# Cross-attention with a gated residual: gate and context laid out with tokens on partitions and 512 weight columns moving

### What is the reference?

```python
B, N, D, M, E = 16, 112, 512, 375, 256        # tokens, width, memory rows, memory width
p = memory @ W_mem.T                          # never formed: W_mem is folded into the queries and after attention
scores = x @ p.T / sqrt(D)
attn = softmax(scores)                        # per batch: 112 x 375
c = attn @ p                                  # memory context, 112 x 512
gate = sigmoid(concat(x, c) @ W_gate.T + b_gate)
f = x + gate * c
out = f * rsqrt(mean(f * f) + 1e-6) * norm_w
```

### Which lines change?

The gate's logits and the context are computed for tiles of 128 tokens on the partitions: x and aT are the stationary operands, and 512 columns of weights move. There are 14 such tiles. Because the features now lie along the free dimension, the bias is added by VectorE from a row broadcast to all partitions, the mean square comes from the accumulator of ScalarE's square, and Pool takes the root with two operations on one column (`pow`); the last tile's root stays on ScalarE. The matmul with 1/D and Pool's sums and output multiplies are gone, and the splitting of x_lo moves from Pool to VectorE (x_hi of groups 2 and 3 from Pool to ScalarE). x is also loaded in token order (`xn`). The loops over groups become unrolled slots, one for each batch i, in which tables say which tile is begun (logits from x), which is finished, and when the queries of a group are computed. Each of the 14 tiles is finished as soon as its batches are attended.

```diff
+FINISHED = {i: i - 2 if i < 9 else i - 3 for i in range(2, B) if i != 9}
+BEGUN = {2: 1, 3: 2, 4: 3, 5: 4, 6: 5, 8: 6, 9: 7, 10: 8, 12: 9, 13: 10, 14: 11, 15: 12}
+QUERIES = {3: 1, 7: 2, 11: 3}
+SPLITS = {2: [(1, 2), (1, 3)], 3: [(2, 0)], 4: [(2, 1)], 5: [(2, 2)], 6: [(2, 3)],
+          7: [(3, 0)], 8: [(3, 1)], 9: [(3, 2)], 10: [(3, 3)]}
...
+        xn = wg[:, 0:XN]
+        gate = wg[:, KD:KD + 2]
+        squares = wg[:, KD + 2]
+        wg2_hi, wg2_lo = x_hi[:, :, 2 * NG:2 * NG + D], x_lo[:, :, 2 * NG:2 * NG + D]
...
+            def queries(g):
+                pe.wait_ge(x_lo_ok[g], KD)
+                pe.wait_ge(ww_lo_ok, KE)
+                pe.wait_ge(q_ready, KE * g)
+                at = slice(g * NG, (g + 1) * NG)
+                for e in range(KE):
+                    for k in range(KD):
+                        mm = three(p_q[e][:, 0:NG], wq_hi[:, k, e * P:(e + 1) * P], wq_lo[:, k, e * P:(e + 1) * P],
+                                   x_hi[:, k, at], x_lo[:, k, at], k == 0, k == KD - 1)
+                    mm.then_inc(q_made, 1)
...
-            def logits_from_x(g, c, ks=range(KD)):
+            def logits_from_x(t, ks=range(KD)):
+                if t >= 2 and 0 in ks:
+                    pe.wait_ge(biased, t - 1)
+                at = slice(t * P, (t + 1) * P)
                 for k in ks:
-                    three(p_logit[c % 2][:, 0:NG], wg_hi[:, k, c * P:(c + 1) * P],
-                          wg_lo[:, k, c * P:(c + 1) * P], x_hi[:, g, k], x_lo[:, g, k], k == 0, False)
-            def logits_from_a(g, c, par):
-                for e in range(KE):
-                    mm = three(p_logit[c % 2][:, 0:NG], ww_hi[:, e, c * P:(c + 1) * P],
-                               ww_lo[:, e, c * P:(c + 1) * P], aT_hi[:, par, e], aT_lo[:, par, e],
+                    pe.wait_ge(wg_lo_ok, k + 1)
+                    three(p_logit[t % 2][:, :], x_hi[:, k, at], x_lo[:, k, at], wg_hi[:, k], wg_lo[:, k], k == 0, False)
+            def logits_from_a(t):
+                pe.wait_ge(ww_lo_ok, KE)
+                pe.wait_ge(aT_ready, batches_of(t))
+                at = slice(t % HALF * P, t % HALF * P + P)
+                for e in range(KE):
+                    mm = three(p_logit[t % 2][:, :], aT_hi[:, e, at], aT_lo[:, e, at], ww_hi[:, e], ww_lo[:, e],
                                False, e == KE - 1)
                 mm.then_inc(logit_made, 1)
-            def context(g, c, par, into=None, rows=ALL):
-                into = into or p_ctx[c % 2]
-                for e in range(KE):
-                    mm = three(into[:, rows], wc_hi[:, e, c * P:(c + 1) * P], wc_lo[:, e, c * P:(c + 1) * P],
-                               aT_hi[:, par, e, rows], aT_lo[:, par, e, rows], e == 0, e == KE - 1)
+            def context(t, into=p_ctx, cols=slice(0, D)):
+                at = slice(t % HALF * P, t % HALF * P + P)
+                for e in range(KE):
+                    mm = three(into[:, cols], aT_hi[:, e, at], aT_lo[:, e, at], wc_hi[:, e, cols], wc_lo[:, e, cols],
+                               e == 0, e == KE - 1)
                 mm.then_inc(ctx_made, 1)
...
-            def mean_square(g):
-                pe.matmul(p_scores[:, 0:NG], mean_of[:, :], sq_sum[:, :], start=True, stop=True).then_inc(mean_made, 1)
-            pe.wait_ge(mean_of_ok, 1)
...
+            attend(1)
+            for i in range(2, B):
+                if i in QUERIES:
+                    queries(QUERIES[i])
+                if i in BEGUN:
+                    logits_from_x(BEGUN[i])
+                transpose_probs(i)
+                if i in FINISHED:
+                    t = FINISHED[i]
+                    logits_from_a(t)
+                    if t == 0:
+                        pe.wait_ge(wc_lo_ok, KE)
+                    else:
+                        pe.wait_ge(gated, t)
+                    context(t)
+                if i + 1 < B:
+                    score(i + 1)
+                attend(i)
+            logits_from_x(T - 1)
+            logits_from_a(T - 1)
+            pe.wait_ge(gated, T - 1)
+            context(T - 1, p_ctx, COLS[0])
+            context(T - 1, p_q[0], COLS[1])
...
+            def tanh(t):
+                act.wait_ge(biased, t + 1)
+                nc.scalar.activation(gate[:, t % 2], gate[:, t % 2], ACT.Tanh, scale=0.5).then_inc(tanh_made, 1)
+            def square(t):
+                act.wait_ge(fused, t + 1)
+                nc.scalar.activation(squares[:, :], xn[:, t % XN], ACT.Square, accum_out=sq_sum[:, t:t + 1])\
+                    .then_inc(sq_made, 1)
...
+            for i in range(2, B):
+                for g, k in SPLITS.get(i, []):
+                    high_x(g, k)
+                if 4 <= i + 2 < B:
+                    high_memory(i + 2)
+                if i in QUERIES:
+                    read_q(QUERIES[i])
+                if i in FINISHED:
+                    tanh(FINISHED[i])
+                if i + 1 < B:
+                    exponentials(i + 1)
+                high_a(i)
+                if i in FINISHED:
+                    square(FINISHED[i])
+            last = T - 1
+            tanh(last)
             nc.scalar.preload_act_table_set("natural_log_exp_and_others")
-            for h, rows in enumerate(HALVES):
-                square(G - 1, KD - 1, h, rows)
-            for h, rows in enumerate(HALVES):
-                root(G + h, p_mean_last[h], rows)
+            for h, cols in enumerate(COLS):
+                act.wait_ge(fused, last + h + 1)
+                nc.scalar.activation(squares[:, cols], xn[:, last % XN, cols], ACT.Square,
+                                     accum_out=sq_sum[:, last + h:last + h + 1]).then_inc(sq_made, 1)
+            act.wait_ge(first_sum_ok, 1)
+            act.wait_ge(sq_made, T + 1)
+            nc.scalar.activation(rstd[:, last:], sq_sum[:, last + 1:], ACT.Ln, scale=1.0 / D,
+                                 bias=mean[:, last:]).then_inc(log_made, 1)
+            act.wait_ge(log_made, 1)
+            nc.scalar.activation(rstd[:, last:], rstd[:, last:], ACT.Exp, scale=-0.5).then_inc(rstd_made, 1)
+            act.wait_ge(rstd_made, T)
+            act.wait_ge(weighted_ok, 1)
+            nc.scalar.activation(xn[:, last % XN, COLS[0]], weighted[:, :], ACT.Copy, scale=rstd[:, last:])\
+                .then_inc(out_left, 1)
+            act.wait_ge(out_left, 1)
+            nc.scalar.dma_start(outN[last, :, COLS[0]], xn[:, last % XN, COLS[0]]).then_inc(stored[last % XN], 16)
...
+            def add_bias(t):
+                dve.wait_ge(logit_made, t + 1)
+                nc.vector.tensor_tensor(gate[:, t % 2], p_logit[t % 2][:, :], bias, ALU.add).then_inc(biased, 1)
+            def gate_context(t, h=0, into=p_ctx, cols=slice(0, D)):
+                dve.wait_ge(tanh_made, t + 1)
+                dve.wait_ge(ctx_made, t + h + 1)
+                nc.vector.scalar_tensor_tensor(out=gate[:, t % 2, cols], in0=gate[:, t % 2, cols], scalar=1.0,
+                                               in1=into[:, cols], op0=ALU.add, op1=ALU.mult).then_inc(gated, 1)
+            def fuse(t, h=0, cols=slice(0, D)):
                 if not h:
-                    dve.wait_ge(tanh_made, KD * g + c + 1)
-                dve.wait_ge(ctx_made, KD * g + c + h + 1)
-                nc.vector.scalar_tensor_tensor(out=gated[:, c % 2, rows], in0=gated[:, c % 2, rows], scalar=1.0,
-                                               in1=p_ctx[(c + h) % 2][:, rows], op0=ALU.add, op1=ALU.mult)\
-                    .then_inc(gated_made, 1)
-            def fuse(g, c, h=0, rows=ALL):
-                dve.wait_ge(gated_made, KD * g + c + h + 1)
-                nc.vector.tensor_tensor(x[:, g, c, rows], x[:, g, c, rows], gated[:, c % 2, rows], ALU.add)\
-                    .then_inc(fused_made, 1)
-            def output(g, c, rows=ALL):
-                nc.vector.scalar_tensor_tensor(out=x[:, g, c, rows], in0=x[:, g, c, rows],
-                                               scalar=bw[:, KD + c:KD + c + 1], in1=rstd[:, rows],
-                                               op0=ALU.mult, op1=ALU.mult).then_inc(out_made, 1)
...
+            dve.wait_ge(ld_rows, 16)
+            for i in range(2, B):
+                normalise(i)
+                if i == 2:
+                    low_x(1, 0)
+                    low_x(1, 1)
+                for g, k in SPLITS.get(i, []):
+                    low_x(g, k)
+                if 4 <= i + 2 < B:
+                    low_memory(i + 2)
+                read_probsT(i)
+                if i in QUERIES:
+                    low_q(QUERIES[i])
+                if i - 1 in FINISHED:
+                    output(FINISHED[i - 1])
+                if i in FINISHED:
+                    add_bias(FINISHED[i])
+                    gate_context(FINISHED[i])
+                    fuse(FINISHED[i])
+                if i + 1 < B:
+                    neg_row_max(i + 1)
+                low_a(i)
+            last = T - 1
+            output(last - 1)
```

(255 more changed lines are left out.)

502 lines of the change are left out of this document (170 added, 332 removed).

### What does the profiler show before the change?

How to read it: one execution, slowest core, us unless ns; L and a number is a source line. 1 busy time by engine, 2 the same in 40 slices (tenths; PEclk the granted TensorE clock), 3 DMA queues, 4 the chain that set the end, 5 groups by cost and what they waited for, 6 DMA issues and landing times.

```text
span 174.9 us, 2641 instructions
## 1 busy us (share of the span) xinstructions
PE 157.8 (90%) x880; PEld 143.8 (82%) x880; DVE 101.5 (58%) x192; ACT 82.1 (47%) x152; POOL 37.1 (21%) x30
## 2 busy tenths in 40 slices
PE   7897999966999999990999999999999999999940
PEld 7676899955999999880999999899999999899920
DVE  1659996765865435499554546286756443732253
ACT  3676982326445225760164314575634225642370
POOL 1000019950002022394001020230002102302230
PEclk9999999999999999999699999999999999999996
DMA  5899999902540502000424220205580000050006
GB/s 145 265 402 346 335 404 420 395 11 93 181 172 6 178 4 90 0 0 17 166 86 175 76 102 0 90 0 178 210 298 0 0 0 0 0 212 0 4 0 210
DMA packets 9735, 23.04 MB, mean 132 GB/s; under 512 B 1152, under 2 KB 4736, under 8 KB 9600
## 3 DMA queue, kind: packets, MB, share of 16 engines
q1 hardware_dynamic: 9728, 22.95, 36.7%
HBM read 19.27 MB, written 3.67 MB: 131 GB/s over the span
## 4 chain that ended last, share of the span: by engine, by line
PE 77%; DVE 6%; issue 4%; ACT 4%; DMA 4%; SPq 2%; DVEq 0%; ACTq 0%
PE p_logit L206 12%; PE p_logit L207 12%; PE p_logit L208 12%; PE p_aT L245 11%; PE p_ctx L206 4%; PE p_ctx L208 4%; PE p_ctx L207 4%; DMA mem_t<-memT 4%; PE p_scores L206 3%; DVE wc_lo L636 3%; PE p_scores L208 3%; PE p_scores L207 3%; PE p_probsT L234 2%; DVE q_lo L557 2%; DVE x L586 1%
## 5 line engine op out<-in xcount | busy, mean ns | idle before, releaser
L206 PE MATMUL p_logit<-x_hi,wg_hi 128*128 (+1 forms) x64 | 24.8, 388 | 0.0
L207 PE MATMUL p_logit<-x_hi,wg_lo 128*128 (+1 forms) x64 | 23.8, 372 | 0.0
L208 PE MATMUL p_logit<-x_lo,wg_hi 128*128 (+1 forms) x64 | 23.6, 369 | 0.0
L245 PEld LDWEIGHTS p_aT<-wq,mem_n 128*128 128x128 f32 x168 | 20.6, 191 | 0.5
L245 PE MATMUL p_aT<-wq,mem_n 128*128 128x112 f32 x168 | 20.8, 273 | 0.0
L532 DVE TENSOR_TENSOR mem_t_lo<-mem_t,mem_t_hi 128x752 fp32r<-128x752 f32 x16 | 18.8, 1173 | 3.4 <-ACT mem_t_hi L414 3.4
L432 ACT ACTIVATE wg<-x 128x448 f32 (+2 forms) x17 | 9.4, 557 | 24.1 <-DVE x L581 24.1
L395 ACT ACTIVATE probs<-p_scores,neg_max 112x375 f32<-112x375 f32 x13 | 7.4, 573 | 26.0 <-DVE neg_max L536 26.0
L574 DVE SCALAR_TENSOR_TENSOR wg<-wg,p_ctx 128x448 f32<-128x448 f32 (+1 forms) x17 | 10.0, 590 | 16.0 <-PE p_ctx L208 11.2
L708 POOL TENSOR_TENSOR wg<-wg 128x448 f32<-128x448 f32 x7 | 8.1, 1153 | 39.4 <-ACT wg L432 39.4
L206 PE MATMUL p_scores<-mem_t_hi,q_hi 128*112 128x376 f32 x26 | 9.6, 368 | 7.0 <-DVE q_lo L557 7.0
(11 more groups left out here) (145 smaller groups left out, 355.4 us busy)
## 6 DMA issues: line engine op xcount, KB each, us to landing
mem_n<-memN SPq DMA_DIRECT2D x16, 384.0 KB, 3.7
mem_t<-memT SPq DMA_DIRECT2D x16, 376.0 KB, 3.5
outT<-x SPq DMA_DIRECT2D x16, 224.0 KB, 2.3
x<-xT SPq DMA_DIRECT2D x3, 896.0 KB, 11.1
wg<-w_gateT SPq DMA_DIRECT2D x1, 1024.0 KB, 9.6
x<-xT SPq DMA_DIRECT2D x4, 224.0 KB, 4.0
wg<-w_gateT SPq DMA_DIRECT2D x1, 768.0 KB, 7.8
wq<-w_mem SPq DMA_DIRECT2D x4, 128.0 KB, 3.5
```

Of the source, the lines that this page charges most:

```text
L206: pe.matmul(out, w_hi, m_hi, start=first, stop=False)
L207: pe.matmul(out, w_lo, m_hi, start=False, stop=False)
L208: return pe.matmul(out, w_hi, m_lo, start=False, stop=last)
L245: mm = pe.matmul(into[:, e * N:(e + 1) * N], mem_n[0:MROWS[t], j, t * E + e * P:t * E + (e + 1) * P], probsT[0:MROWS[t], j % 2, t * N:(t + ...
```

### How long did it take before?

| | us |
|---|---|
| median of 3 runs (range) | 176.81 (176.73 to 177.77) |
| span of the profiled execution | 174.9 |
| TensorE busy, weight loads busy | 157.8 (90%), 143.8 (82%) |
| VectorE busy | 101.5 (58%) |
| ScalarE busy | 82.1 (47%) |
| Pool busy | 37.1 (21%) |
| TensorE busy from 90 to 160 us | 70.0 of 70.0 |
| start of the last issued gate matmul; end of the span | 164.6; 174.9 |

### What happened to the run time?

The kernel now needs 21.3% more time.

| | us |
|---|---|
| median of 4 runs (range) | 214.65 (213.91 to 215.68) |
| before, same comparison | 176.82 (176.73 to 177.77) |
| ratio to before | 1.213, 95% interval 1.209 to 1.217 |
| span of the profiled execution | 213.9 |

The kernel is 37.8 us slower. The forecast was 169.5 us. The page of the changed kernel: busy times, granted clock by fortieths of the span, then the chain that ended last by engine and by line.

What follows compares the result with a forecast made beforehand. The prediction took TensorE to bound the kernel, busy 157.8 of 174.9 us. Gains of 11.5 us led to 165.3, and about 4 us given back in VectorE-bound slots made 169.5 us (before: 176.81), range 162 to 177.

Steps and rivals of the forecast that it cites:

- its account of a slot: Middle slots: VectorE's strictly ordered work of 6.7 us plus waits made about 8.8 us, against 8.2 us of TensorE work.
- The slower case that the prediction named: Ten slots: VectorE waits do not overlap, 1.5 us more each, plus 5; about 180 us; slower by over 1% 0.09.
- The round trip with 4 us to give back: Some ten slots bound by VectorE's 8.8 us against TensorE's 8.2, each losing roughly 0.4 us, 4 us in all.
- The layout term: Gate and context matmuls: 384 of 448 columns become 336 of 512, 78.5 against 77.3 us, saving 1.2 us.
- the three mean-square pairs: Mean-square matmul pairs inside the loop, 0.77 us each, go from TensorE: 2.3 us saved.
- TensorE's wait for q_lo: Before scores: of 7.0 us waiting, about 5 should go with the queries put ahead of gate work.
- from the start of the last logit matmul to the end of the span: The tail: one tile of 128 tokens instead of 448, less output work, one square root instead of two; 3 us saved.
- the 11.5 forecast: Gain on the path, 1.2 + 2.3 + 5 + 3 us, to 165.3 us before the slots' loss.
- the output step alone: Output on VectorE, 1,137 ns for 448 columns beside Pool's multiply, should fall towards 617 ns as Pool stops streaming.

### Why was the prediction wrong?

The forecast was 169.5 us, from 176.8, and the kernel took 214.65. It was wrong in direction, and the omission of one chain of waits is what turned it round.

**Main cause: a ring of DMA loads.** The changed kernel asks for the transposed memory of batch i+2 (mem_t, 376 KB) in slot i, on the one in-order queue of SyncE, behind a store that waits for an output of slot i-1, a token-order load of x, and the load of the untransposed memory (375 KB) that waits for the attend of batch i-1; and ScalarE and VectorE must split mem_t before VectorE copies the transposed probabilities that the attend of batch i (the matmuls that form aT) needs. Each slot (the work for one batch) so contains end to end, on average, 3.56 us from the copy to the issue of mem_t, 6.75 us until it has landed and its split starts, and 1.72 us until the next copy: 12.03 us, where the same slots took 8.43 us once TensorE was the limit. With mem_t asked for one slot earlier and in front, and nothing else changed, the kernel took 172.5 us: 42.1 us were lost to the order of loads. The reason is shown from both ends, for moving the splits behind the attend's results, with the loads as they were, gave 180.9 us.

**Which link closed it.** The load's wait for the attend was not enough by itself: with a fifth buffer that took this wait away the kernel still took 206.9 us. Swapping only the two loads inside the slot gave 178.0 us: on average mem_t was then split 4.3 us after its issue instead of 6.8, and issued 1.4 us earlier after the copy. So the load in front of it made the slot as long as it was, and by these means its 375 KB weigh more than its wait; a swap that keeps the wait was not tried.

**The step of the prediction that failed** is its account of a slot: it added VectorE's operations, its waits for tanh, exponential and aT, and set 8.8 us against TensorE's 8.2. The load of mem_t, which takes 3.5 us to landing on the page of the kernel before, was in neither sum. It had put the wait for this load at nothing; it was 63.0 us on ScalarE, and 41% of the chain that ended last. (The account was loose beside that: 8.8 against 8.2 is 0.6 us a slot and not the 0.4 that it gave back.) The new order of SyncE's program was in the diff, but it was read as a list and not as a chain of waits. The kernel before had the same two and four buffers without this ring: it issued all its loads before its first store, asked for mem_t and the untransposed memory of a batch as soon as the attend of four batches earlier and the split of two batches earlier were done, and had two of a group's four mem_t splits behind a copy of the probabilities. The slower case that the prediction named (VectorE's waits do not overlap, about 180 us) was the wrong mechanism as well.

**The round trip with 4 us to give back** did not exist. With the loads in front, TensorE was busy 35.0 of 35.0 us from 60 to 95 us, and slots were 8.25 us. VectorE worked 24.9 us in that window, 5.9 a slot against the 6.7 summed; mem_t's split took 0.94 us and not 1.17 (a mean before of fifteen at 0.93 to 0.94 and one at 4.75 us), and its waits in one slot, 0.98 for aT and 0.70 for tanh, were below the 2.1 taken. Leaving the bias add out of the changed kernel brought 6.6 us (208.05), where 0 to 3 were expected, and about 10 or more if it had set the slot: it acts on the ring by a way that is not settled.

**The layout term** was right in kind: 512 columns were spaced 0.23 us, as forecast from other 512-column matmuls before, so 336 of them need 78.0 us where 384 of 448 columns needed 78.5; 1.2 us of gain were forecast, 0.5 came. Tokens as the stationary operand neither cost nor gain anything that shows.

**The other terms**, read from the kernel with the loads in front, which was 4.7 us faster than the kernel before run beside it (177.19 us): the three mean-square pairs of 0.77 us are gone (2.3 us); TensorE's wait for q_lo, the low part of the queries, which a score needs, fell from 7.0 to 1.5 us (5.5, forecast 5, but see below); from the start of the last logit matmul to the end of the span it took 8.1 us instead of 10.3 (2.2, forecast 3). With the 0.5 us of matmul spacing that is 10.5 us, near the 11.5 forecast. By this sum 5.8 us were given back. They fit the start, where TensorE stood still 6.1 us while a mem_t landed behind other loads, and where gate matmuls were 0.43 us apart after that; but this is worked out from the sum and not shown. HBM reads are 23.3 MB where they were 19.3, as x is also read in token order and bias and norm rows are broadcast. That these extra bytes cause the late landing was not tried.

**The term for q_lo came out by a cause that the prediction did not give.** It expected 5 us from putting the queries ahead of gate work. The longest of the three waits, 4.06 us of the 7.0, has another cause in the trace of the kernel before: VectorE's split of mem_t stood ahead of the split of the queries, and took 4.75 us beside Pool's split of x where it took 0.94 without.

```profile
76.46 4.27 POOL L697 TENSOR_TENSOR x_lo<-x,x_hi 128x1792 fp32r<-128x1792 f32 x1
76.78 4.75 DVE L532 TENSOR_TENSOR mem_t_lo<-mem_t,mem_t_hi 128x752 fp32r<-128x752 f32 x1
81.46 0.61 DVE L557 SCALAR_TENSOR_TENSOR q_lo<-p_q,q_hi 128x448 fp32r<-128x448 f32 x1
82.73 0.45 PE L206 MATMUL p_scores<-mem_t_hi,q_hi 128*112 128x376 f32 x1 [4.06 <-DVE q_lo L557]
```

So most of this term fits the end of Pool's streaming, which the prediction had priced on the output step alone; that its number came out is partly luck. No run has the new order of queries with Pool's streaming kept, so the two are not separated.

**The clock** followed, it did not lead. The granted clock averaged 0.91 of full speed in the changed kernel, with stretches at its lower level of 1.2 GHz after TensorE had stood still for 5.7, 6.5 and 3.8 us (waits that ended at 38.1, 51.2 and 137.8 us); with the loads in front it averaged 0.98. Part of the 42 us is thus matmuls at the lower level: after the first of these waits gate matmuls of 512 columns were 0.43 us apart (granted clock 0.50 from 38.5 to 42.6 us), and over the whole kernel the same 818 matmuls kept TensorE busy for 168.5 us against 154.3.

### What carries over to other kernels?

When a loop over slots is reordered, write down for each load the last thing it waits for, including everything ahead of it on its in-order queue, and the first thing that its consumer blocks; if both lie in neighbouring slots, landing time is part of the period, even where the DMA engines have time to spare (their share was 0.4 here). Ask for the load that is needed first ahead of loads and stores that wait for late work, one slot earlier than seems enough. A sum of engine work can be near right in its terms and still say nothing about the time.

### What did the runs show of the hardware?

**VectorE beside a streaming Pool.** Operations of VectorE that read two tensors in SBUF took up to 6.6 times as long while Pool streamed. In the kernel before, the split of mem_t took 0.93 to 0.94 us in fifteen of sixteen cases, and 4.75 us in the one that ran beside Pool's split of x (76.8 us, 4.27 us on Pool); it ended 0.8 us after Pool's operation, as if it had waited that out first. The two halves of wc's split took 0.82 and 4.54 us beside Pool's work on x, and 0.69 and 0.68 us in the changed kernel without that work (first row before, second after):

```profile
L636 DVE SCALAR_TENSOR_TENSOR wc_lo<-wc,wc_hi 128x512 fp32r<-128x512 f32 x2 | 5.3, 2679 | 0.0
...
L594 DVE SCALAR_TENSOR_TENSOR wc_lo<-wc,wc_hi 128x512 fp32r<-128x512 f32 x2 | 1.3, 688 | 2.2 <-ACT wc_hi L450 2.2
```

The Trainium skill, "GPSIMD Engine Reference", section "1. Specifications", states that GpSimd shares its SBUF interfaces with VectorE, in contention with instructions that have two SBUF inputs; these durations agree. It mattered for the time of the kernel before: TensorE waited 4.06 us right behind the slow split of mem_t, and 1.4 us behind that of wc. The output step went from 1,137 ns for 448 columns to 743 for 512 (means); before, five of the nine took 0.67 to 0.69 us and the other four 1.58 to 2.10.

Pool's root cost little: 549 ns for the power and 282 ns for the mean, on one column, thirteen times, and VectorE waited 1.1 us for it, once, in the last slots.
